# Residuals in PSUM, weight clips on VectorE, keys of tile 1 on GpSimd, and new orders in the engines' queues

### Which function is being tuned?

```python
def reference(x, ctx, ...):
    x = x + retention(layernorm(x), ctx, ctx)     # 16 heads of 8, xpos rotation, decay mask, no softmax
    x = x + ffn0(layernorm(x), w1, w2)            # 128 -> 512 -> 128, weights to {-1,0,1}*mean|w|, 8-bit activations, gelu
    x = x + attention(layernorm(x), ctx, Wq, bq, Wk, bk, Wv, bv, Wo, bo)   # 16 heads of 8, softmax over 64 keys
    x = x + ffn1(layernorm(x), W_exp, butterfly up, gelu, butterfly down, W_con, biases)
    return x
# quant_weight(w): s = mean(|w|); clip(round(w / s), -1, 1) * s
# quant_act(x):    step = max(|x|) / 127 per token; clip(round(x / step)) * step
# butterfly(y, w, 512): 9 stages of 2x2 products of pairs at distance 1, 2, 4, ... 256
```

### What does the change do?

- GpSimd's clips of both weight matrices go to VectorE; the means and scales of the two matrices are taken one at a time.
- The keys of tile 1 are rotated on GpSimd instead of VectorE; the rotations go by tile; the tables `q_cos`, `q_sin` and the coefficients come with `x` in one transfer.
- The spread of the keys over head groups goes from VectorE (2 operations) to ScalarE (4), the last stage of the up tree from VectorE to GpSimd, and the upper half of the quantisation of `g` from ScalarE to VectorE.
- `x2` is written to PSUM, and `normalise` reads PSUM and subtracts the mean itself (the operation `centre` is gone). TensorE adds the residual `x2` to the attention's output through a product with the identity, so `x3` forms in PSUM; ScalarE copies `x2` and `x3` to SBUF.
- The bias rows are padded to 128 partitions of zeros.
- Queue orders of all engines are new; fillers go from 28 to 17, and none is left behind the transposes of `g`.

```diff
-    "x_pack": _columns(("x_tok", TILES * D)),
-    "q_pack": _columns(("q_cos", D // 2), ("q_sin", D), ("up_hi", 2 * 2 * NC), ("dn_hi", 2 * 2 * NC)),
+    "x_pack": _columns(("x_tok", TILES * D), ("q_cos", D // 2), ("q_sin", D), ("up_hi", 2 * 2 * NC), ("dn_hi", 2 * 2 * NC)),
...
+            def rotate_k1():
+                gp.wait_ge(loaded["k_pack"], 16)
+                gp.wait_ge(r_k, 1)
+                nc.gpsimd.tensor_tensor(by_pair(k_u1[:]), by_pair(c_tok[:, 1]), rotation("k", 0), ALU.mult)
+                nc.gpsimd.tensor_tensor(by_pair(k_us1[:]), by_pair(c_tok[:, 1], True), rotation("k", 1), ALU.mult
+                                        ).then_inc(r_ku1, 1)
+                gp.wait_ge(r_ku1, 1)
+                nc.gpsimd.tensor_tensor(k0_1[:], k_u1[:], k_us1[:], ALU.add).then_inc(r_k1, 1)
+            def spread_key_bias():
+                gp.wait_ge(loaded["ctx_pack"], 16)
+                nc.gpsimd.tensor_tensor(bk_mask[:], mask4, field["bk"].broadcast_to([P, H4]), ALU.mult).then_inc(bk_spread, 1)
...
-            def clip_weights(i):
-                gp.wait_ge(w_round, i + 1)
-                nc.gpsimd.tensor_scalar(wr[:, i], wr[:, i], MAGIC - 1.0, MAGIC + 1.0, ALU.max, ALU.min).then_inc(w_clip, 1)
...
+            rotate_k1()
             key_times_value_1(0)
             key_times_value_1(1)
             retention_std()
             for k in range(2):
                 spread_coefficients(k)
             eps_times_std(0)
-            clip_weights(0)
-            clip_weights(1)
+            spread_key_bias()
+            tree_up(1)
+            tree_up(2)
             eps_times_std(1)
-            for s in range(1, 6):
-                tree_up(s)
-            for s in range(1, 7):
-                tree_dn(s)
+            tree_up(3)
+            tree_up(4)
+            tree_up(5)
+            tree_up(6)
+            scale_dn(1)
+            tree_dn(1)
             reciprocal_std(2, 0)
-            scale_dn(1)
+            tree_dn(2)
+            tree_dn(3)
+            tree_dn(4)
             reciprocal_std(2, 1)
             scale_up()
             add_up()
+            tree_dn(5)
             add_dn()
             scale_dn(0)
+            tree_dn(6)
             sum_dn()
+            mix_bias()
             reciprocal_std(3, 0)
-            mix_bias()
             reciprocal_std(3, 1)
...
+            def spread_k(h):
+                act.wait_ge(a_kp, 1)
+                act.wait_ge(bk_spread, 1)
+                nc.scalar.activation(ke[:, h].rearrange("p b m -> p (b m)"), bank[0][:, 0:B * S], ACT.Identity,
+                                     scale=mask4[:, h:h + 1], bias=bk_mask[:, h:h + 1]).then_inc(a_ke, 1)
...
+            def keep_x2(t):
+                act.wait_ge(a_xn, t + 1)
+                nc.scalar.activation(x2[:, t], residual(t), ACT.Copy).then_inc(x2_kept, 1)
+            def keep_x3(t):
+                act.wait_ge(m_xn, t + 1)
+                nc.scalar.activation(x3[:, t], projected(t), ACT.Copy).then_inc(x3_kept, 1)
...
             act.wait_ge(scratch_ok, 1)
             load_table(ACT.Gelu)
-            centre_x0()
+            for t in range(TILES):
+                centre_x0(t)
             variance_x0()
             weight_sums(0)
             weight_sums(1)
             round_weights(0)
+            ternary_weights(0)
             round_weights(1)
-            ternary_weights(0)
+            spread_k(0)
             round_x(0)
+            spread_k(1)
+            place_v1(0)
             gelu(0)
+            round_x(1)
+            gelu(1)
+            quantise_g(0)
             ternary_weights(1)
-            round_x(1)
-            quantise_g(0)
-            gelu(1)
             round_g(0)
-            place_v1()
+            spread_k(2)
             quantise_g(1)
+            place_v1(1)
+            round_g(1)
+            spread_k(3)
             evacuate_up(0)
-            round_g(1)
+            evacuate_xn(0)
             evacuate_up(1)
-            evacuate_xn(0)
             place_q(0)
+            keep_x2(0)
             load_table(ACT.Exp)
             evacuate_xn(1)
+            keep_x2(1)
             place_q(1)
             softmax_exp(0)
             softmax_exp(1)
             evacuate_pt(2)
             evacuate_pt(3, slice(0, 2))
             evacuate_o(0)
+            load_table(ACT.Gelu)
+            evacuate_o(1)
             evacuate_wup()
-            evacuate_o(1)
-            load_table(ACT.Gelu)
-            for t in range(TILES):
-                gelu_up(t)
+            keep_x3(0)
+            for c in range(NC):
+                gelu_up(0, c)
+            gelu_up(1, 0)
+            keep_x3(1)
+            for c in range(1, NC):
+                gelu_up(1, c)
...
+            def clip_weights(i):
+                dve.wait_ge(w_round, i + 1)
+                nc.vector.tensor_scalar(wr[:, i], wr[:, i], MAGIC - 1.0, MAGIC + 1.0, ALU.max, ALU.min).then_inc(w_clip, 1)
+            def quantise_g_high(t):
+                dve.wait_ge(t_gr, t + 1)
+                nc.vector.tensor_scalar(gq[:, t, HID // 2:HID], gl[:, t, HID // 2:HID], qscale[:, 1, t:t + 1], MAGIC, ALU.mult,
+                                        ALU.add).then_inc(t_gqh, 1)
...
-                nc.vector.scalar_tensor_tensor(x2[:, t], bank[6 + t][:, 0:D], deq[:, 1, t:t + 1], x1[:, t],
+                nc.vector.scalar_tensor_tensor(residual(t), bank[6 + t][:, 0:D], deq[:, 1, t:t + 1], x1[:, t],
                                                ALU.mult, ALU.add).then_inc(x_ok[2], 1)
-            def centre(n, t):
-                src, done = (x2, x2_centred) if n == 2 else (x3, x3_centred)
+            def normalise(n, t):
+                src, dst, done = (residual(t), xn, a_xn) if n == 2 else (projected(t), xm, m_xn)
                 dve.wait_ge(stats[n], t + 1)
-                nc.vector.tensor_scalar(centred(t), src[:, t], mv[:, n, t, 0:1], None, ALU.subtract).then_inc(done, 1)
-            def normalise(n, t):
-                dst, ready, done = (xn, x2_centred, a_xn) if n == 2 else (xm, x3_centred, m_xn)
-                dve.wait_ge(ready, t + 1)
                 dve.wait_ge(rstd_ok[n], t + 1)
-                nc.vector.tensor_scalar(dst[:, t], centred(t), rstd[:, n, t:t + 1], None, ALU.mult).then_inc(done, 1)
+                nc.vector.tensor_scalar(dst[:, t], src, mv[:, n, t, 0:1], rstd[:, n, t:t + 1], ALU.subtract, ALU.mult
+                                        ).then_inc(done, 1)
...
-            rotate_k(0)
-            rotate_k(1)
-            add_k(0)
-            add_k(1)
+                nc.vector.tensor_copy(w_dn[:], bank[5].rearrange("p (c o) -> p c o", c=NC)).then_inc(f_wdn, 1)
+            def add_mlp(t):
+                dve.wait_ge(x3_kept, t + 1)
+                dve.wait_ge(m_y, t + 1)
+                nc.vector.tensor_tensor(x4[:, t], bank[t][:, 0:D], x3[:, t], ALU.add).then_inc(x_ok[4], 1)
+            rotate_k0()
             key_times_value_0(0)
             key_times_value_0(1)
             rotate_q(0)
-            rotate_q(1)
-            add_q()
             query_times_state(0, 0)
             query_times_state(0, 1)
+            rotate_q(1)
             query_times_state(1, 0)
+            weight_mean(0)
+            weight_scale(0)
+            query_times_state(1, 1)
+            clip_weights(0)
             add_retention(0)
             raw_statistics(1, 0)
-            weight_means()
+            weight_mean(1)
             statistics(1, 0)
-            weight_scales()
             centre_x(0)
             measure_x(0)
-            query_times_state(1, 1)
+            weight_scale(1)
+            add_retention(1)
             step_x(0)
+            raw_statistics(1, 1)
             invert_step_x(0)
             quantise_x(0)
+            statistics(1, 1)
             dequantise_x(0)
-            add_retention(1)
-            raw_statistics(1, 1)
-            statistics(1, 1)
             centre_x(1)
             measure_x(1)
             step_x(1)
             invert_step_x(1)
             quantise_x(1)
+            dequantise_x(1)
             measure_g(0)
             step_g(0)
-            dequantise_x(1)
+            quantise_g_high(0)
+            clip_weights(1)
             dequantise_g(0)
-            spread_k(0)
-            last_tree_up()
             measure_g(1)
             step_g(1)
+            quantise_g_high(1)
             add_ternary(0)
             raw_statistics(2, 0)
             statistics(2, 0)
-            centre(2, 0)
             dequantise_g(1)
             normalise(2, 0)
-            spread_k(2)
             add_ternary(1)
             raw_statistics(2, 1)
             statistics(2, 1)
-            centre(2, 1)
             normalise(2, 1)
             for u in range(UNITS):
                 subtract_max(u)
             evacuate_pt3()
             invert_weights(1)
             divide_values(1)
-            add_projected(3, 0)
             raw_statistics(3, 0)
             statistics(3, 0)
-            centre(3, 0)
```

(159 more changed lines are left out.)

82 lines of the change are left out of this document (32 added, 50 removed).

### What does the profiler show before the change?

How to read it: one execution, slowest core, us unless ns; L and a number is a source line. 1 busy time by engine, 2 the same in 40 slices (tenths; PEclk the granted TensorE clock), 3 DMA queues, 4 the chain that set the end, 5 groups by cost and what they waited for, 6 DMA issues and landing times.

```text
span 48.7 us, 910 instructions; the slowest of 8 cores (48.1 to 48.7 us)
## 1 busy us (share of the span) xinstructions
PE 40.0 (82%) x298; PEld 25.2 (52%) x298; DVE 28.9 (59%) x87; ACT 25.5 (52%) x61; POOL 31.6 (65%) x58
## 2 busy tenths in 40 slices
PE   1999699699995952886957988999999999899900
PEld 1333241695881601353822332588768984769900
DVE  0009939928969229998369499993061669930220
ACT  3804923701906642899825947768258077173500
POOL 5840799951899988898999999999920046600000
PEclk9999999999999999999999999999999999999999
DMA  0397489999930000000000000000000000000011
GB/s 0 47 268 35 73 298 308 313 305 317 325 145 3 0 0 0 20 0 7 0 0 0 0 0 0 0 0 0 13 0 0 0 0 0 7 0 0 0 54 54
DMA packets 1883, 3.16 MB, mean 65 GB/s; under 512 B 211, under 2 KB 1110, under 8 KB 1878
## 3 DMA queue, kind: packets, MB, share of 16 engines
q1 hardware_dynamic: 1878, 3.10, 22.9%
HBM read 2.97 MB, written 0.13 MB: 64 GB/s over the span
## 4 chain that ended last, share of the span: by engine, by line
PE 36%; POOL 30%; DMA 11%; DVE 10%; issue 5%; SPq 2%; ACT 1%; DVEq 0%
DMA q_pack_s<-q_pack_dram 11%; POOL wr L398 8%; POOL gdn L337 7%; PE high_banks L1036 5%; PE low_banks L1077 4%; PE score_banks L1093 4%; PE score_banks L925 4%; POOL mixed L350 4%; PE low_banks L1107 4%; POOL gup L322 4%; PE low_banks L1024 3%; PE score_banks L1003 3%; POOL rstd L292 2%; POOL eps_std L309 2%; PE high_banks L1050 2%
## 5 line engine op out<-in xcount | busy, mean ns | idle before, releaser
L910 PE MATMUL score_banks<-warm 128*128 128x512 bf16 x16 | 6.0, 508 | 1.0 <-DVE warm L617 1.0
L925 PEld LDWEIGHTS score_banks<-qs,ident 128*128 128x128 f32 x32 | 3.9, 191 | 1.5 <-issue 1.3
L925 PE MATMUL score_banks<-qs,ident 128*128 128x128 f32 x32 | 4.2, 279 | 0.5 <-DVE qs L654 0.5
L489 ACT ACT_TABLE_LOAD x3 | 3.8, 1283 | 0.8 <-PEq L1271 0.8
L398 POOL TENSOR_SCALAR wr<-wr 128x512 f32<-128x512 f32 x2 | 3.9, 1930 | 0.2
L910 PEld LDWEIGHTS score_banks<-warm 128*128 128x128 bf16 x16 | 2.0, 133 | 3.3 <-issue 2.2
L393 POOL TENSOR_TENSOR kv<-k,k_pack_s 128x512 f32<-128x512 f32 x2 | 2.3, 1162 | 2.0 <-DVE k L629 2.0
L290 POOL TENSOR_SCALAR veps<-mv 128x1 f32<-128x1 f32 x4 | 0.9, 226 | 4.1 <-DVE mv L664 4.1
L337 POOL TENSOR_TENSOR gdn<-tree_dn_pack_s,gdn 128x32 f32<-128x32 f32 (+4 forms) x5 | 3.3, 659 | 0.4
L570 ACT ACTIVATE gt<-score_banks,b_up 128x128 f32<-128x128 f32 x8 | 2.3, 368 | 2.4 <-PE score_banks L1093 2.4
L535 ACT ACTIVATE pe_<-sh 128x512 f32<-128x512 f32 x4 | 2.5, 626 | 0.7 <-DVE sh L790 0.7
(11 more groups left out here) (142 smaller groups left out, 105.8 us busy)
## 6 DMA issues: line engine op xcount, KB each, us to landing
w_pack_s<-w_pack_dram SPq DMA_DIRECT2D x2, 256.0 KB, 6.0
tree_up_pack_s<-tree_up_pack_dram SPq DMA_DIRECT2D x1, 508.0 KB, 8.2
tree_dn_pack_s<-tree_dn_pack_dram SPq DMA_DIRECT2D x1, 508.0 KB, 9.4
up_pack_s<-up_pack_dram SPq DMA_DIRECT2D x1, 260.0 KB, 8.8
dn_pack_s<-dn_pack_dram SPq DMA_DIRECT2D x1, 256.0 KB, 8.9
k_pack_s<-k_pack_dram SPq DMA_DIRECT2D x1, 224.0 KB, 2.9
ctx_pack_s<-ctx_pack_dram SPq DMA_DIRECT2D x1, 194.5 KB, 6.7
attn_pack_s<-attn_pack_dram SPq DMA_DIRECT2D x1, 193.0 KB, 6.7
```

What stands on the lines that cost most here:

```text
L489: nc.scalar.activation(scratch[:, 1:2], scratch[:, 0:1], function)
L910: nc.tensor.matmul(bank[b][:], warm[:].broadcast_to([P, P]), warm[:].broadcast_to([P, 512]), start=True, stop=True)
L925: last = nc.tensor.matmul(bank[4 + t][:, 0:P], ident[:], qs[:, t, d, :], start=(d == 0), stop=(d == HD - 1))
```

### How long did it take before?

| | |
|---|---|
| time, median of 3 runs (lowest, highest) | 50.41 us (50.33, 52.26) |
| the profiled execution, its own time | 50.41 us |
| span of its slowest core (core 6), from first to last instruction | 48.7 us |
| spans of the eight cores | 48.1 to 48.7 us |
| mean granted TensorE clock of core 6 (cores 2 and 4) | 1.000 (0.965) |
| busy share of the span: PE, DVE, ACT, POOL | 82%, 59%, 52%, 65% |
| of PE's 40.0 us, the fillers into `score_banks` (16 of 28) | 6.0 us |

### What happened to the run time?

Slower: a run takes 10.3% more time than it did.

| | before | after |
|---|---|---|
| time, median | 50.4 us | 55.47 us (54.87 to 55.49) |
| ratio, after to before | | 1.103 (95% interval 1.094 to 1.112) |
| profiled execution, its own time | 50.41 us | 54.87 us |
| span of its slowest core | 48.7 us | 53.1 us (core 5) |
| spans of all cores | 48.1 to 48.7 us | 50.2 to 53.1 us |

The kernel is 10% slower. The ratio is taken from executions that are not over 1.5% above the fastest of their kernel and in which neither half of the chip fell behind the other at a lower clock; with every execution counted, the kernel before has a median of 51.33 us (50.33 to 56.14). First the cores' view: span and mean granted TensorE clock of each core of the kernel after.

The account below looks back on a forecast made before the run. Bound until about 30 us by a chain of small steps between engines, with GpSimd in the way, then by TensorE's queue; 50.4 - 1.5 - 0.8 + 0.9 - 0.3 - 0.4 = 48.3 us, range 46.9 to 49.9 us.

Parts of the forecast that it names:

- strongest way to the other side: Third norm: without fillers the granted clock drops, attention matmuls take twice as long, kernel ends near 51.5 us; slower: 0.09.
- full in all slices: TensorE's granted clock before the change, as the prediction read it from the profile, with the fillers in place.
- Several microseconds: Attention, if the clock drops around the third norm: how long its matmuls would take twice as long.
- The clips off GpSimd: Ahead of tile 1's quantisation: both weight clips leave GpSimd, VectorE's 1.71 us wait goes, tile 1's scores start 1.5 us earlier.
- 0.2 us given back on ScalarE: ScalarE: key spread in pieces ahead of tile 0's rounding, and the exponential's table load between queries, cost 0.2 us.
- mixing products moved: Attention: the second pair of mixing products, 1.06 us on the chain, goes to TensorE's wait for the softmax's division: minus 0.8.
- residual through PSUM: Attention output: one more pair of matmuls per tile, priced like the 0.48 us bias pair: plus 0.9 for two tiles.
- addition gone: VectorE: the addition of 0.29 us is no longer needed with the residual through PSUM: minus 0.3.
- the output bias: Tile 1's output bias, 0.48 us after the transpose it was said to delay, goes ahead of the last norm: minus 0.4.
- The merged load: Kernel start: the merged transfer lands later than x alone and centring starts behind it; counted as nothing.

### Why was the prediction wrong?

The prediction was 48.3 us, in a range of 46.9 to 49.9 us, with a chance of 0.09 for slower; the measured time was 55.47 us, 10% slower than before. **The main cause is TensorE's granted clock.** The change leaves out the fillers around the third norm (matmuls that no one reads), the clock falls to half at 21 to 28 us, and it stays there to between 36 and 45 us, through the stage that TensorE's queue bounds. With six fillers put back around the norm and nothing else touched the kernel took 48.96 us; with four more in the ternary MLP, 47.68 us; with those four alone, 53.91 us. Taking the six out of the kernel before took that to 62.17 us.

**The step that failed** is the weighing of the clock. The prediction had the mechanism, as its strongest way to the other side: the clock drops around the third norm once the fillers are gone, and the time would be near 51.5 us. It then gave it a small chance (0.09 for slower) and left the clock out of the sum. The evidence was there: before the change two cores had fallen to half speed between 20 and 24 us, with all fillers in place. The page of the slowest core, with its full clock, hid that, and the prediction read it as "full in all slices"; the mean clock of 0.965 of cores 2 and 4 told it. The page's row of core 2 before the change (that of core 4 is the same):

```profile
PEclk9999999999999999855799999999999999999999
```

That dip cost nothing before, as GpSimd's queue led up to the third norm: cores 2 and 4 placed the queries of tile 1 at 28.94 and 29.01 us, the others at 28.66 to 29.27 us. In the changed kernel it has a price: with the six fillers back, cores with the same dip had spans 1.1 to 1.7 us longer than those without. And the kernel before had little reserve: in two of fifteen later executions of it one core had a mean clock of 0.873, and the time was 55.40 and 55.47 us.

**Its size was off too**, by duration, not by depth. The prediction priced the clock at 51.5 - 48.3 = 3.2 us; with the ten fillers back the kernel is 7.8 us faster (55.47 against 47.68 us). "Several microseconds" at half clock was meant; on core 3 it was 13.7 us (mean clock 0.867 over 51.3 us: 0.133 x 2 x 51.3), on core 5 20.5 us. On core 3 after the change, the first scores start at 25.70 us and the last addition ends at 49.31 us, 23.6 us; with all ten fillers back the same stretch takes 17.9 us on core 4 (25.94 to 43.88 us). The difference, 5.7 us, is what core 3's span lost (51.3 against 45.4 to 45.9 us).

The same work holds a full clock and does not soon restore a low one. Core 3 from 30 to 40 us, after the change and then with the ten fillers back (the last filler runs before 28 us):

```profile
30.00:40.00 10.00, 10.00 (x73) 7.71 (x73) 3.74 (x7) 4.14 (x8) 5.91 (x8) 0.50 0.01 2
...
30.00:40.00 10.00, 10.00 (x124) 8.77 (x120) 5.75 (x16) 6.13 (x14) 7.30 (x12) 1.00 0.01 2
```

PE is busy for 10.00 us in both, at a clock of 0.50 and of 1.00. With a block of six BF16 matmuls of 512 columns put into the changed kernel behind the last scores, at 32.0 to 33.6 us, every core was back at full clock by 37.0 us, and the kernel took 53.55 us; without it the last core was back at 44.6 us.

**The sum itself**, at full clock, came near in part by luck: -2.1 us was forecast, and -2.7 us is measured with all fillers but one back (47.68 us, ratio 0.947 to the kernel before), but its terms missed in opposite directions. The timeline of that kernel, core 4, its slowest:

```profile
16.19 0.21 DVE L763 TENSOR_SCALAR qstep<-amax,eps_std 128x1 f32<-128x1 f32 x1 [0.27 <-POOL eps_std L321]
...
28.31 0.37 ACT L563 ACTIVATE q_s<-low_banks,attn_pack_s 128x128 f32<-128x128 f32 x1 [0.41 <-PE low_banks L1024]
...
34.08 0.39 PE L1080 MATMUL high_banks<-bias_rows,ones 128*128 128x128 f32 x2
...
34.30 0.39 PE L1081 MATMUL high_banks<-x,ident 128*128 128x128 f32 x2
...
38.17 0.29 DVE L709 BATCH_NORM_STATS2 bst<-high_banks 128x6 f32<-128x128 f32 x1
...
43.59 0.29 DVE L865 TENSOR_TENSOR x<-low_banks,x 128x128 f32<-128x128 f32 x1 [0.60 <-PE low_banks L1145]
```

The same places in the kernel before, core 6, its slowest; the matmul pair here is the bias alone:

```profile
29.27 0.37 ACT L529 ACTIVATE q_s<-high_banks,attn_pack_s 128x128 f32<-128x128 f32 x1 [0.58 <-PE high_banks L993]
...
37.67 0.48 PE L1048 MATMUL high_banks<-bo_row,ones 1*128 1x128 f32 x2
...
38.08 0.49 PE L1050 MATMUL high_banks<-attn_pack_s,ont 128*128 128x128 f32 x2
...
40.77 0.28 DVE L659 BATCH_NORM_STATS2 bst<-x 128x6 f32<-128x128 f32 x1
...
46.39 0.29 DVE L827 TENSOR_TENSOR x<-low_banks,x 128x128 f32<-128x128 f32 x1 [0.60 <-PE low_banks L1107]
```

The chain of waits of core 4 with the ten fillers back, the second clip and the first of five fillers on it:

```profile
19.03 1.19 DVE wr L739
...
22.26 0.22 PE high_banks L940
```

The chain of core 6 before, the bias of tile 0 and three pairs of products of the butterfly's down part:

```profile
37.74 0.41 PE high_banks L1048 x2
...
38.57 0.45 PE score_banks L1068 x4
...
39.12 0.22 PE score_banks L1068 x2
```

- The clips off GpSimd were to start the scores of tile 1 1.5 us earlier, after 0.2 us given back on ScalarE. The wait for GpSimd did shrink from 1.71 to 0.27 us, but the queries of tile 1 are placed only 0.96 us earlier (28.31 against 29.27 us; 0.67 us by the medians of the eight cores). The chain of waits now goes through the second clip, 1.19 us on VectorE, and through five of the fillers, 1.2 us in all. The forecast was for a kernel without these fillers; what it would do at full clock without them no run shows.
- From those queries to the last norm's statistics of tile 1 the prediction counted -0.8 (mixing products moved) +0.9 (residual through PSUM) -0.3 us (addition gone), -0.2 in all. Measured: 11.50 us before, 9.86 us with the fillers, -1.64 us. The residual was priced too high. On the chains the bias pairs of the two tiles had 0.82 us before; bias and residual together have 0.90 us now, so the residual added 0.1 us and not 0.9. A row's length of a matmul group is not what it adds to the queue: bias and residual start 0.22 us apart, where their rows read 0.39 us each. And the bias pair itself got cheaper, from 0.41 to 0.22 us from its start to the next one's; it now has 128 partitions, where it had one, and the prediction counted nothing for that. About 0.6 us of the rest fits an order that the prediction did not count: three pairs of the down part's products, 0.67 us on the chain ahead of the attention's last addition before, now come behind it.
- From there to the last addition: 5.62 us before, 5.42 us with the fillers, -0.2 us instead of the -0.4 us counted for the output bias. This stretch also took in the products moved out of the one before. The output bias of tile 1 did not delay the transpose, as the prediction has it: it stood behind that transpose in the queue and ahead of the down products.
- The merged load was counted as nothing, and nothing came of it for tile 0. It landed 3.0 to 4.3 us behind its issue over the eight cores of the changed kernel, where `x` alone took 2.8 to 3.3 us before: on most cores the centring does start later, as the prediction said. The tables had taken 3.6 to 5.1 us. VectorE's wait for the tables is gone, but on core 3 the first multiplication by the state then waited 0.42 us for TensorE's prefix products, and the retention's result is added to tile 0 at 11.5 to 12.1 us, where it was 10.4 to 11.1 us before.

### What carries over to other kernels?

A filler is priced by the clock it holds, not by the slot it takes: before dropping one, look at the granted clock of every core, not of the slowest alone, and take a dip anywhere as a warning that there is little reserve, also where it costs nothing yet. Where a clock drop is the rival, price it by all the TensorE-bound work that follows, since being busy need not end it. And test an order of queues with the clock held full, so that the gain of the order and the loss of the clock are seen apart.

### What did the runs show of the hardware?

On core 3 the half clock outlasted 10 us of unbroken FP32 work (transposes, scores of 256 columns, mixing products of 256 columns, values of 18 columns, bias and residual products), which ran at full clock where the clock had not fallen before it. With six BF16 matmuls of 512 columns in the queue all eight cores were back at full clock 1.9 to 3.8 us behind the start of the block.

A pair of FP32 products of 128 columns took 0.41 us, from its start to the next one's, with one or two partitions of bias rows, and 0.22 us with the rows padded to 128 partitions. No run changes the padding alone, but three such pairs before and four after read so.

VectorE's `tensor_scalar` between SBUF tensors took 0.44 and 1.26 us for the same 128x512 clip, and 0.35 and 0.68 us for the same 128x256 quantisation. The timeline of core 3 after the change, what overlapped them:

```profile
11.55 0.44 DVE L739 TENSOR_SCALAR wr<-wr 128x512 f32<-128x512 f32 x1
...
15.87 2.84 POOL L334 TENSOR_TENSOR gup<-tree_up_pack_s,gup 128x64 f32<-128x64 f32 x4
...
18.17 0.68 DVE L744 TENSOR_SCALAR gq<-gl,qscale 128x256 f32<-128x256 f32 x1
...
18.66 2.27 POOL L362 TENSOR_TENSOR mixed<-dn_pack_s,x_pack_s 128x512 f32<-128x512 f32 x2
...
21.17 0.35 DVE L744 TENSOR_SCALAR gq<-gl,qscale 128x256 f32<-128x256 f32 x1
```

The long ones start while a large GpSimd operation runs, and GpSimd's pair itself takes 2.27 us where a pair of this form took 2.04 us before. The Trainium skill, "SBUF — State Buffer", section "SBUF: two separate sides", says that VectorE's operations in a 2-port mode and GpSimd's hold one pair of ports in turn, each for its whole instruction. The long times agree with that. The short clip doesn't quite: it starts 0.16 us before the end of a GpSimd pair (9.65 us, 2.06 us long) and takes only 0.02 us more than the 0.42 us of cores where nothing overlaps; times on GpSimd are rough, and no run here takes the overlap away. If the overlap is the reason, moving the clip off GpSimd did not free it of GpSimd: 0.8 us of the second clip's 1.26 us is the difference to the first.
